# Two FFN ends summed on TensorE, ones matmuls on TensorE, and linear logits for the second FFN, in a macaron block on one Trainium2 core

## The chip, the core and the metric

The kernel runs on one core of one Trainium2 chip. The metric is the device time of one execution in microseconds, as the median of three runs. The core has five engines that run their own instruction streams and meet at semaphores: TensorE (PE), VectorE (DVE), ScalarE (ACT), GpSimd (POOL) and SyncE (SP), the last of which issues only transfers. Transfers run on 16 DMA engines.

## The reference

`x` is 4 sequences of 512 tokens with 128 channels, 2048 tokens in float32. Cut to what matters:

```python
x = x + 0.5 * ffn(layernorm(x))
x = x + attn(layernorm(x))
x = x + 0.5 * ffn(layernorm(x))

def attn(x):                       # a scan over tokens, doubling its reach
    q, v = split(x @ attn_W + attn_b)
    n = 1
    while n < t:                   # 9 steps
        prev = concat([identity] * n, q[:, :t - n])
        f = concat([prev, q]) @ freq_W + freq_b
        z = concat([sin(f), cos(f)]) @ out_W + out_b
        q = z / (max(abs(z)) + EPS)
        n *= 2
    return (q * v) @ proj_W + proj_b

def ffn(x):                        # 8 experts, each takes its 256 best tokens
    xn = x * rsqrt(mean(x * x) + EPS) * norm_weight
    probs = softmax(xn @ router_w.T + router_b)
    gates, idx = top_k(probs.T, 256)
    ye = gelu(xn[idx] @ fc1_w.T + fc1_b) @ fc2_w.T + fc2_b
    out = zeros.at[idx].add(ye * gates)
    gate_sums = zeros.at[idx].add(gates)
    return out / maximum(gate_sums, 1e-9)
```

## The kernel before

Tokens lie on the 128 partitions in 16 tiles (`xres`, tile `g` holds 128 tokens x 128 channels); four tiles are a batch, one sequence. The whole program is written out engine by engine in `build`, and each engine runs its block in the order written. There is no scheduler.

**First FFN.** SP issues the loads one behind the other (L342 to L364): the router, the four batches of `x` (L345), the four batches of `x` transposed into `tok_t` (L347), the constants (L348 to L350), and the weights of the attention. DVE takes mean and variance of each tile (`token_stats`, L637 and L640) and inverse roots by a polynomial (`inverse_root`, L647 to L659, ten small instructions on 16 or 8 tiles at once). PE makes the logits in `logit_tiles` (L1001, 16 matmuls of 8 columns); each float32 matmul stands in the trace as two records. DVE and ACT make the softmax (L686 to L712), ACT, POOL and DVE spread the probabilities out in `prob_wide`, and PE transposes them into the PSUM tensor `quad` (L1034). Seven rounds of a search follow, in which DVE (L725) and ACT (L536) each compare one half of the tokens with a candidate threshold, then the ranks, and the list `token_i` of each expert's tokens.

**Experts.** POOL gathers the rows of all eight experts (L469, 16 indirect transfers), and then scatters the results of all eight (L481, 16 indirect transfers) into two accumulators in DRAM, `acc0` for even and `acc1` for odd experts. Between them, expert by expert, PE transposes the rows (`take`, L1078), multiplies by the first weights (`fc1`, L1087), ACT applies gelu (L558), PE multiplies by the second (`fc2`, L1101), and DVE adds the bias and gates the result (L835, L839). PE's order is `take(e+1)`, `fc1(e)`, `fc2(e-1)`. A scatter of expert e waits for L839 of that expert.

**End of an FFN.** SP reads both accumulators back into `acc_sb`, 256 KB a batch (`read_back`, L383): all four batches of `acc0` once the last even scatter has landed, then all four of `acc1` once the last odd one has. DVE adds `acc0` times half the inverse of the gates' sum onto `xres` ahead (`residual_ahead`), and `acc1` batch by batch (`residual`, both L856, one tile each). In the first FFN the new statistics follow for each batch, then the inverse roots for half the tiles, and DVE and ACT normalise them (L666, L505). In the second FFN SP stores each batch when it is complete (L398).

**Attention.** PE transposes the normalised tiles (L988), ACT copies them to `tok_t` (L583), PE makes q and v (L1158), ACT adds their biases (L588, L590), and the scan begins: 9 steps x 4 batches = 36 units, each of which PE enters with `phases` (L1134, L1137) and leaves with `scanned` (L1173, L1178) and `back` (L1190). A unit waits for ACT's sines (L605, L607), which wait for DVE's fractions (L911, L914). After the last unit DVE multiplies q by v (L956), PE projects (`projected`, L1218, with the bias in L1220), DVE adds the result onto `xres` (L961) and takes the statistics again.

**Second FFN.** PE transposes `xres` (L988), ACT copies (L516), PE makes the logits (L1001), and from L686 on it is the code of the first.

## Time and profile before

| | |
|---|---|
| median of 3 runs | 345.61 us (345.60, 345.61, 347.97) |
| the profiled execution | 346.5 us |
| its span, first to last instruction | 344.7 us |
| PE busy | 217.6 us (63%) |
| DVE busy | 210.6 us (61%) |
| ACT busy | 151.5 us (44%) |
| POOL busy | 116.2 us (34%) |
| mean granted TensorE clock | 0.81 of full |

The profile is of one execution. The time of that execution is 1.8 us above its span, which lies around the span, and 0.9 us above the median. Times in the trace are microseconds from the start of the span. A granted clock of 1.00 is 2.4 GHz and one of 0.50 is 1.2 GHz. The clock is recorded when it changes; the column shows 1.00 ahead of the first record.

### The profile page before, as it was taken

To read this page: it belongs to the slowest core of one execution; us is meant where nothing else is said; L and a number is where in the kernel's file an instruction comes from. 1 tells how busy PE (TensorE), PEld (TensorE's weight loads), DVE (VectorE), ACT (ScalarE), POOL (GpSimd) and SP (SyncE) were. 2 spreads that over 40 slices of the span, in tenths; PEclk is the share of its full clock that TensorE was granted. 3 is DMA by queue.
4 is the path that set the end of the run, shared out by engine and by line. 5 is a ranking of instruction groups with operands and counts; after the bars stand their busy time and mean duration, and the time that the engine had idled before them with its cause. 6 is when DMAs were issued, how large, how long until landed. Compare 5 with 4: busy or idle time off the path is not lost.

```text
span 344.7 us, 5409 instructions
## 1 busy us (share of the span) xinstructions
PE 217.6 (63%) x1746; PEld 166.8 (48%) x1746; DVE 210.6 (61%) x744; ACT 151.5 (44%) x341; POOL 116.2 (34%) x124
## 2 busy tenths in 40 slices
PE   0840134999500668999999999998740217999100
PEld 0840023899400334666666666666730115999000
DVE  4559773234225954888888888889658781333155
ACT  1035322443300367777777787773246231443000
POOL 2289707778840000000000000000087027778810
PEclk9995555899955599999999999999665555999755
DMA  7883952213463000000000000000003002223367
GB/s 188 277 370 128 343 208 52 58 51 36 36 146 122 0 1 2 2 0 2 2 2 0 2 2 2 0 2 2 1 0 130 0 9 57 59 46 35 36 156 224
DMA packets 14934, 24.02 MB, mean 70 GB/s; under 512 B 3008, under 2 KB 8896, under 8 KB 14400
## 3 DMA queue, kind: packets, MB, share of 16 engines
q1 hardware_dynamic: 9600, 15.20, 13.4%
q0 software_dynamic: 5312, 8.52, 11.4%
q8 instruction: 14, 0.23, 0.3%
q14 instruction: 8, 0.07, 0.1%
HBM read 14.15 MB, written 9.57 MB: 69 GB/s over the span
## 4 chain that ended last, share of the span: by engine, by line
PE 50%; DVE 23%; DMA 9%; POOL 7%; issue 6%; ACT 3%; SPq 1%; POOLq 1%; DVEq 0%
PE quad L1087 7%; POOL acc L481 7%; PE quad L1134 6%; PE bank L1190 6%; PE quad L1173 5%; PE pair L1173 5%; PE pair L1101 5%; DVE compared L725 5%; PE quad L1137 4%; DMA acc<-y_gated,token_i 4%; PE pair L1001 4%; DVE xres L856 3%; PE quad L1034 2%; DMA acc_sb<-acc 2%; DMA tok_t<-in_x_t 2%
## 5 line engine op out<-in xcount | busy, mean ns | idle before, releaser
L445 POOL COPY prob_wide<-normed 128x512 f32<-128x512 f32 x2 | 1.3, 662 | 154.4 <-DVE normed L701 154.4
L481 POOL DMA_INDIRECT acc<-y_gated,token_i x32 | 45.2, 1414 | 9.8 <-issue 9.1
L558 ACT ACTIVATE hidden<-quad,weights 128x256 f32<-128x256 f32 x64 | 26.9, 471 | 42.8 <-PE quad L1087 42.5
L469 POOL DMA_INDIRECT taken<-rows,token_i x32 | 30.5, 954 | 36.9 <-DVE token_i L816 27.7
L1087 PE MATMUL quad<-taken_t,weights 128*128 128x256 f32 x128 | 35.1, 422 | 1.6 <-DVE taken_t L827 1.3
L856 DVE SCALAR_TENSOR_TENSOR xres<-acc_sb,gate_sum,xres 128x128 f32<-128x128 f32 x64 | 17.9, 347 | 26.1 <-DMA acc_sb<-acc 25.7
L1101 PEld LDWEIGHTS pair<-weights,hidden 128*128 128x128 f32 x256 | 30.8, 192 | 0.7
L1101 PE MATMUL pair<-weights,hidden 128*128 128x128 f32 x256 | 30.8, 275 | 0.0
L835 DVE TENSOR_TENSOR y_sum<-pair,fc_bias 128x256 f32<-128x256 f32 x16 | 6.8, 425 | 38.0 <-PE pair L1101 38.0
L1087 PEld LDWEIGHTS quad<-taken_t,weights 128*128 128x128 f32 x128 | 25.8, 213 | 6.6 <-DVE taken_t L827 3.2
L911 DVE SCALAR_TENSOR_TENSOR frac<-turns,phase 128x256 f32<-128x256 f32 x36 | 15.3, 425 | 17.6 <-ACT turns L574 17.2
L571 ACT ACTIVATE phase<-quad,freq_col 128x256 f32<-128x256 f32 x36 | 17.1, 474 | 17.7 <-PE quad L1137 17.7
L457 POOL TENSOR_SCALAR normed<-xres,mv,newton 128x128 f32<-128x128 f32 x32 | 24.8, 783 | 0.0
L1190 PE MATMUL bank<-cf,q_tok 128*128 128x128 f32 x144 | 23.7, 287 | 0.0
L1134 PE MATMUL quad<-q,freq_sb 128*64 128x256 f32 x144 | 23.5, 404 | 0.0
L600 ACT ACTIVATE q<-bank 128x512 f32<-128x512 f32 x36 | 20.9, 581 | 4.3 <-PE bank L1190 4.3
L1137 PE MATMUL quad<-q,freq_sb 128*64 128x256 f32 x144 | 21.7, 379 | 0.0
L1173 PE MATMUL quad<-out_w_sb,waves 64*128 64x128 f32 x288 | 20.9, 285 | 1.0 <-ACT waves L607 1.0
L1173 PEld LDWEIGHTS quad<-out_w_sb,waves 64*128 64x128 f32 x288 | 17.5, 187 | 8.0 <-ACT waves L607 8.0
L1173 PE MATMUL pair<-out_w_sb,waves 64*128 64x128 f32 x288 | 20.9, 285 | 0.6 <-ACT waves L607 0.6
L1173 PEld LDWEIGHTS pair<-out_w_sb,waves 64*128 64x128 f32 x288 | 17.5, 187 | 7.3 <-ACT waves L607 7.3
L988 PE MATMUL bank<-cf,normed 128*128 128x128 f32 x16 | 3.2, 352 | 27.6 <-DVE normed L666 27.4
(169 smaller groups left out, 441.5 us busy)
## 6 DMA issues: line engine op xcount, KB each, us to landing
weights<-in_blob SPq DMA_DIRECT2D x8, 514.0 KB, 8.5
acc<-acc_sb POOLq DMA_DIRECT2D x4, 1024.0 KB, 7.5
acc_sb<-acc SPq DMA_DIRECT2D x16, 256.0 KB, 4.2
rows<-normed SPq DMA_DIRECT2D x4, 544.0 KB, 2.7
xres<-in_x SPq DMA_DIRECT2D x4, 256.0 KB, 4.1
tok_t<-in_x_t SPq DMA_DIRECT2D x4, 256.0 KB, 6.1
out<-xres SPq DMA_DIRECT2D x4, 256.0 KB, 2.3
fc_bias<-in_fc_b SPq DMA_DIRECT2D x1, 512.0 KB, 5.4
```

The costliest lines, as they stand in the source:

```text
L457: ins = nc.gpsimd.tensor_scalar(normed[:, g, 0:C], xres[:, g, :], mv[:, g, 0:1], newton[:, 1, g:g + 1], ALU.subtract, ALU.mult)
L469: nc.gpsimd.indirect_dma_start(out=taken[:, e, c, :], out_offset=None, in_=rows_dram[k], in_offset=bass.IndirectOffsetOnAxis(ap=token_i[:, ...
L481: nc.gpsimd.indirect_dma_start(out=acc_dram[k][e % 2], out_offset=bass.IndirectOffsetOnAxis(ap=token_i[:, n:n + 1], axis=0), in_=y_gated[: ...
L558: ins = nc.scalar.activation(hidden[:, e % 2, ft, :], quad[:, 2 * (e % 2) + half, t * CAP:(t + 1) * CAP], ACT.Gelu, bias=weights[:, e, FF ...
L600: nc.scalar.activation(q[:, b, PAD:PAD + SEQ], bank[b % 2][:, :], ACT.Copy).then_inc(a_q, 1)
L856: ins = nc.vector.scalar_tensor_tensor(xres[:, g, :], acc_sb[:, par, g, :], gate_sum[:, g:g + 1], xres[:, g, :], ALU.mult, ALU.add)
L1087: ins = nc.tensor.matmul(quad[:, 2 * (e % 2) + ft // 2, (ft % 2) * CAP:(ft % 2 + 1) * CAP], weights[:, e, ft * P:(ft + 1) * P], taken_t[:, ...
L1101: ins = nc.tensor.matmul(bank[2 + e % 2][:, c * P:(c + 1) * P], hidden[:, e % 2, ft, c * P:(c + 1) * P], weights[:, e, FF + ft * C:FF + (f ...
L1134: nc.tensor.matmul(quad[half * NF:(half + 1) * NF, b % 2, 0:HALF], freq_sb[:, 1, :], q[:, b, PAD + half * HALF:PAD + (half + 1) * HALF], s ...
L1137: ins = nc.tensor.matmul(quad[half * NF:(half + 1) * NF, b % 2, 0:HALF], freq_sb[:, 0, :], q[:, b, PAD + half * HALF - shift:PAD + (half + ...
L1173: nc.tensor.matmul(z_ps[:, half, t * P:(t + 1) * P], waves[rows, b % 2, wave, t * P:(t + 1) * P], out_w_sb[rows, wave, :], start=t == 0 an ...
L1190: ins = nc.tensor.transpose(bank[b % 2][:, t * P:(t + 1) * P], q_tok[:, b % 2, t, :], ident)
```

## The change

It has two halves, made together.

*Ones matmuls, load order, linear logits.* `keep_warm(n)` issues n matmuls of a tile of ones by 512 columns of ones, bfloat16, into a PSUM bank that nobody reads. It stands at the start (4, then 8), after the first logits (22), in the middle of the first FFN's end (8) and after the projection (28). The loads of `x` and of its transpose are interleaved. The second FFN's logits are no longer made from the new `x`: the router is linear, so the kernel adds the router's product with the old normalised x (`old_logits`, two times 8 tiles, made on PE beside the q and v matmuls, scaled by DVE into `lin_pre`) and the router's product with the projection, for which `proj_w_sb` gets eight more columns (one small matmul in the first FFN). So the transposes of `xres`, their copies and L1001 fall away in the second FFN. The projection is added to `xres` in PSUM by an identity matmul (`residual_in`), its bias by DVE ahead of the scan (`add_bias`, 4 instructions), the statistics read PSUM, and ACT copies the sum back to `xres` in six pieces.

*Sums on PE.* At the end of both FFNs PE adds x (identity x `xres`, 4 matmuls of 512 columns) and both accumulators (`add_acc`, 32 matmuls of 128 columns, whose stationary operand is the accumulator's scale on a diagonal, `diag`) in `quad`. ACT makes `diag` with 16 activations behind the gelus of expert 1. DVE takes the statistics from PSUM, ACT copies x back. The read-backs of batches 2 and 3 of `acc0` now stand behind those of batches 0 and 1 of `acc1`.

```diff
+            load_x(0)
+            load_x(1)
+            load_x_t(0)
+            load_x(2)
+            load_x_t(1)
+            load_x(3)
+            load_x_t(2)
+            load_x_t(3)
...
                 sp.wait_ge(f["acc0"], acc_done(EXPERTS // 2))
-                for b in range(BATCHES):
+                read_back(0, 0)
+                read_back(0, 1)
+
+                sp.wait_ge(f["acc1"], acc_done(EXPERTS // 2))
+                read_back(1, 0)
+                read_back(1, 1)
+                for b in (2, 3):
                     read_back(0, b)
-
-                sp.wait_ge(f["acc1"], acc_done(EXPERTS // 2))
-                for b in range(BATCHES):
                     read_back(1, b)
...
+                    if e == 1:
+
+                        act.wait_ge(f["gate"], k + 1)
+                        for g in range(TILES):
+                            ins = nc.scalar.activation(diag[:, g, :], ident, ACT.Copy, scale=gate_sum[:, g:g + 1])
+                        ins.then_inc(f["diag"], 1)
...
+            def keep_warm(times):
+
+                for n in range(times):
+                    nc.tensor.matmul(bank[1], ones3[:, :],
+                                     ones3[:, :].rearrange("p (a m) -> p a m", a=1).to_broadcast([P, TPB, P]),
+                                     start=True, stop=True)
...
+                def add_acc(par, b):
+
+                    pe.wait_ge(s_back[par][b], 16 * (k + 1))
+                    for t in range(TPB):
+                        g = b * TPB + t
+                        ins = nc.tensor.matmul(quad[:, b, t * C:(t + 1) * C], diag[:, g, :], acc_sb[:, par, g, :],
+                                               start=False, stop=par == 1 and t == TPB - 1, skip_group_check=True)
+                    if par:
+                        ins.then_inc(f["sum_ps"], 1)
+
+                pe.wait_ge(f["hid"], 2 * EXPERTS)
+                for b in range(BATCHES):
+                    nc.tensor.matmul(quad[:, b, :], ident, xres[:, b * TPB:(b + 1) * TPB, :],
+                                     start=True, stop=False, skip_group_check=True)
+                pe.wait_ge(f["diag"], k + 1)
+                add_acc(0, 0)
+                add_acc(0, 1)
+                add_acc(1, 0)
+                add_acc(1, 1)
+                if k == 0:
+                    keep_warm(8)
+                for b in (2, 3):
+                    add_acc(0, b)
+                    add_acc(1, b)
...
+            def old_logits(half):
+
+                ps = old_ps[half]
+                pe.wait_ge(a_norm_t, 2 * half + 2)
+                if half == 0:
+                    pe.wait_ge(a_qv, 1)
+                for n in range(TILES // 2):
+                    g = half * TILES // 2 + n
+                    ins = nc.tensor.matmul(ps[:, n * EXPERTS:(n + 1) * EXPERTS],
+                                           tok_t[:, g // TPB, g % TPB * P:(g % TPB + 1) * P], router_c[:, :],
+                                           start=True, stop=True)
+                ins.then_inc(a_old_ps, 1)
...
+            pe.wait_ge(a_gated, 2)
+            back(3, u - 1, first=True)
             projected(0)
+            residual_in(4)
+            residual_in(5)
             projected(1)
-            back(3, u - 1)
             projected(2)
             projected(3)
+            keep_warm(28)
             ffn_pe(1)
```

PE from the last experts' `fc2` of the first FFN to the first sines' matmul of the attention, before (L988 transposes, L1158 makes q and v, L1134 and L1137 are `phases`):

```order
L1101 MATMUL pair<-weights,hidden 128x128 x16
L988 MATMUL bank<-cf,normed 128x128 x8
L1158 MATMUL pair<-tok_t,attn_w_sb 128x512 x2
L1158 MATMUL quad<-tok_t,attn_w_sb 128x512 x2
L988 MATMUL bank<-cf,normed 128x128 x8
L1134 MATMUL quad<-q,freq_sb 64x256 x2
L1137 MATMUL quad<-q,freq_sb 64x256 x2
```

The same place on PE with the change (L1236 is the identity on x, L1229 `add_acc`, L1095 the ones, L1281 `old_logits`):

```order
L1206 MATMUL pair<-weights,hidden 128x128 x16
L1236 MATMUL quad<-xres,cf 128x512 x4
L1229 MATMUL quad<-acc_sb,diag 128x128 x16
L1095 MATMUL bank<-ones 128x512 x8
L1229 MATMUL quad<-acc_sb,diag 128x128 x16
L1089 MATMUL bank<-cf,normed 128x128 x8
L1302 MATMUL pair<-tok_t,attn_w_sb 128x512 x2
L1302 MATMUL quad<-tok_t,attn_w_sb 128x512 x2
L1281 MATMUL pair<-router_c,tok_t 128x8 x8
L1089 MATMUL bank<-cf,normed 128x128 x8
```

All 32 sums of the four batches now stand ahead of the first transposes of the attention, and the first `old_logits` between the q and v matmuls and the second transposes.

PE at the end of the scan, from `back` of the last unit to the transposes of the probabilities, before (`projected` of batches 0 and 1 stands ahead of these rows):

```order
L1190 MATMUL bank<-cf,q_tok 128x128 x4
L1218 MATMUL quad<-proj_w_sb,gated 128x128 x4
L1220 MATMUL quad<-bias,ones 128x512
L1218 MATMUL quad<-proj_w_sb,gated 128x128 x4
L1220 MATMUL quad<-bias,ones 128x512
L988 MATMUL bank<-cf,xres 128x128 x8
L1001 MATMUL pair<-router_c,tok_t 128x8 x8
L988 MATMUL bank<-cf,xres 128x128 x8
L1001 MATMUL pair<-router_c,tok_t 128x8 x8
L1034 MATMUL quad<-cf,prob_wide 128x128 x16
```

The same place with the change (L1360 is `residual_in`, L1336 `back`, L1369 `projected`):

```order
L1336 MATMUL bank<-cf,q_tok 128x128 x4
L1360 MATMUL quad<-xres,cf 128x3x128 x3
L1336 MATMUL bank<-cf,q_tok 128x128 x4
L1369 MATMUL quad<-proj_w_sb,gated 128x136 x4
L1360 MATMUL pair<-xres,cf 128x2x128 x2
L1369 MATMUL quad<-proj_w_sb,gated 128x136 x8
L1369 MATMUL pair<-proj_w_sb,gated 128x136 x4
L1095 MATMUL bank<-ones 128x512 x28
L1133 MATMUL quad<-cf,prob_wide 128x128 x16
```

The second transposes and logits of the second FFN are gone, and 28 ones matmuls stand where they stood.

## Rows read from the trace of the kernel before

**Rows 1.** Chain that ended last, its start: start, us, what.

```profile
3.05 5.50 DMA tok_t<-in_x_t
```

**Rows 2.** Timeline, start: start, us, engine, line, tiles, count, idle before.

```profile
8.69 6.96 PE L1001 MATMUL pair<-router_c,tok_t 128*128 128x8 f32 x32 [5.14 <-DMA tok_t<-in_x_t]
...
15.76 0.29 DVE L686 TENSOR_TENSOR logits<-pair,newton 128x128 f32<-128x128 f32 x1 [2.75 <-PE pair L1001]
...
19.11 3.61 PE L1034 MATMUL quad<-cf,prob_wide 128*128 128x128 f32 x16 [3.46 <-ACT prob_wide L526]
...
22.99 1.11 ACT L536 ACTIVATE signs<-quad,cand_neg 128x1024 bf16<-128x1024 f32 x1
```

**Rows 3.** Page, part 6: KB each, median us from issue to landing.

```profile
tok_t<-in_x_t SPq DMA_DIRECT2D x4, 256.0 KB, 6.1
```

**Rows 4.** Windows: stretch, us, busy PE, PEld, DVE, ACT, POOL, granted clock, DMA share, GB/s.

```profile
60.00:65.00 5.00, 4.85 (x19) 3.75 (x18) 0.91 (x2) 2.12 (x6) 3.78 (x5) 0.65 0.22 52
244.00:245.00 1.00, 0.75 (x6) 0.51 (x4) 0.86 (x5) 1.00 (x2) 0.00 (x0) 0.71 0.00 0
254.00:255.00 1.00, 1.00 (x7) 0.90 (x5) 0.96 (x3) 0.00 (x0) 1.00 (x2) 0.67 0.00 0
```

**Rows 5.** Timeline, experts of the first FFN; the second row is the chain's.

```profile
63.94 1.70 ACT L558 ACTIVATE hidden<-quad,weights 128x256 f32<-128x256 f32 x4 [1.99 <-PE quad L1087]
...
72.23 1.78 PE pair L1101 x16
...
81.97 0.48 DVE L839 TENSOR_SCALAR y_gated<-y_sum,taken 128x128 f32<-128x128 f32 x2
...
84.71 1.55 POOL L481 DMA_INDIRECT acc<-y_gated,token_i  x1 [0.30 <-issue]
```

**Rows 6.** Landing of the scatters L481, and the chain past the last one.

```profile
DMA to landing us min/median/max: 2.2/3.3/6.4
...
97.68 6.23 DMA acc<-y_gated,token_i
103.92 3.28 DMA acc_sb<-acc
```

**Rows 7.** Timeline, end of the first FFN to the scan; the last row is the chain's.

```profile
107.23 1.14 DVE L856 SCALAR_TENSOR_TENSOR xres<-acc_sb,gate_sum,xres 128x128 f32<-128x128 f32 x4 [3.51 <-DMA acc_sb<-acc]
108.40 0.87 DVE L637 BATCH_NORM_STATS2 stats<-xres 128x6 f32<-128x128 f32 x4
...
114.10 0.17 DVE L659 SCALAR_TENSOR_TENSOR shift_by<-mv,newton 128x8 f32<-128x8 f32 x1
...
114.30 1.65 ACT L505 ACTIVATE normed<-xres,shift_by,newton 128x128 f32<-128x128 f32 x4 [25.19 <-DVE shift_by L659]
...
117.11 3.78 PE L1158 MATMUL pair<-tok_t,attn_w_sb 128*128 128x512 f32 x4
...
135.98 1.09 PE pair L1173 x16
```

**Rows 8.** Timeline, end of the scan to the search of the second FFN.

```profile
230.84 1.16 PE L1173 MATMUL pair<-out_w_sb,waves 64*128 64x128 f32 x16 [0.56 <-ACT waves L607]
...
239.84 0.39 PE L1220 MATMUL quad<-bias,ones 3*128 3x512 bf16 x1
...
241.50 1.95 PE L1001 MATMUL pair<-router_c,tok_t 128*128 128x8 f32 x16 [0.25 <-ACT tok_t L516]
...
248.32 0.29 DVE L686 TENSOR_TENSOR logits<-pair,newton 128x128 f32<-128x128 f32 x1 [2.48 <-PE pair L1001]
248.64 0.29 DVE L691 TENSOR_TENSOR logits<-logits,router_bias 128x128 f32<-128x128 f32 x1
...
251.57 3.45 PE L1034 MATMUL quad<-cf,prob_wide 128*128 128x128 f32 x16 [3.36 <-ACT prob_wide L526]
...
255.29 1.11 ACT L536 ACTIVATE signs<-quad,cand_neg 128x1024 bf16<-128x1024 f32 x1
```

**Rows 9.** Timeline, last sums of DVE in the second FFN.

```profile
337.30 4.67 DVE L856 SCALAR_TENSOR_TENSOR xres<-acc_sb,gate_sum,xres 128x128 f32<-128x128 f32 x16 [1.78 <-DMA acc_sb<-acc]
```

More of the change, by code:

```diff
@@ L263, in build @@
             "normed": "Pool: half of the tiles are normalised",
-            "raw_ps": "PE: a batch of the residual stream transposed, in PSUM",
-            "raw_t": "ACT: the same in tok_t",
             "logit": "PE: a batch's logits in PSUM",
@@ L303, in build @@
             "acc1": "Pool: the same of odd experts",
-            "res": "DVE: a batch of the residual stream is complete",
-        }
-        ffn = [{n: sem(f"s{k}_{n}") for n in ffn_signals} for k in range(2)]
+            "gate": "DVE: half the inverse of each token's sum of gates",
+            "diag": "ACT: the same on the diagonals of `diag`",
+            "sum_ps": "PE: x and both accumulators of a batch are added, in PSUM",
+        }
+        once = {n: sem(f"s_{n}") for n in ONCE}
+        ffn = [{n: once[n] if n in once else sem(f"s{k}_{n}") for n in ffn_signals} for k in range(2)]
+        a_stat = sem("a_stat")
+        a_x = sem("a_x")
+        s_res = [sem(f"s_res{n}") for n in range(2)]
+        s_lin_rb = sem("s_lin_rb")
+        s_lin = sem("s_lin")
+        a_biased = sem("a_biased")
+        a_old_ps = sem("a_old_ps")
+        a_old = sem("a_old")
+        a_read = sem("a_read")
         a_shift = sem("a_shift")
@@ L328, in build, with proj_ps @@
         own_tiles = TILES - SIGN_TILES
+        def proj_ps(n):
+            first, end = GROUPS[n]
+            whole = quad[:, n, :] if n < 4 else pair[:, n - 4, :]
+            return whole[:, 0:(end - first) * WIDE].rearrange("p (t w) -> p t w", w=WIDE)
         def acc_done(experts):
@@ L513, in ffn_act @@
                 if k:
[L514 to L517 removed]
+                    for n, (first, end) in enumerate(GROUPS):
+                        act.wait_ge(a_read, 1 if n < 4 else 2)
+                        nc.scalar.activation(xres[:, first:end, :], proj_ps(n)[:, :, 0:C], ACT.Copy).then_inc(a_res, 1)
+                act.wait_ge(f["centred"], k + 1)
                 nc.scalar.activation(expd[:, :, :], logits[:, :, :], ACT.Exp).then_inc(f["exp"], 1)
@@ new lines, in gate, with group_stats @@
+                nc.vector.tensor_tensor(gated[:, b, :], whole, v[:, b, :], ALU.mult).then_inc(a_gated, 1)
+            def group_stats(n):
+                first, end = GROUPS[n]
+                dve.wait_ge(a_proj, n + 1)
+                for g in range(first, end):
+                    chain.mark(nc.vector.bn_stats(stats[:, g, :], proj_ps(n)[:, g - first, 0:C]))
+                chain.wait()
+                for g in range(first, end):
+                    chain.mark(nc.vector.bn_aggr(mv[:, g, :], stats[:, g, :]))
```

320 lines of the change are left out of this document (192 added, 128 removed).

## The prediction

> **What bounds the kernel now.** I read the chain of waits first, then the timeline at each place the change touches, and the windows for the granted clock. No one engine bounds the kernel. The chain runs in five stretches, and what is gained in a stretch is gained at its end.
>
> The start: the transposed x lands at 8.55 [rows 1], PE's logits L1001 take 6.96 us for 32 records, DVE goes on at 15.76, the transposes L1034 take 3.61 us and ACT's first comparison starts at 22.99 [rows 2]. L1001 runs at 0.217 us a record, against 1.95 / 16 = 0.122 us in the second FFN [rows 8]: the start runs at the 1.2 GHz level, although the clock column shows 1.00 there.
>
> The experts: POOL's transfers are back to back and end the stretch. DVE has y of expert 4 at 82.45, its scatter starts at 84.71, so PE has a slack of 2.3 us [rows 5].
>
> The FFN's end: the last scatter lands 6.23 us after it starts, where the median is 3.3, while the four read-backs of `acc0` travel with it. `acc1` is back 3.28 us later [rows 6]. Then DVE needs 107.23 to 114.27 for two batches and the roots, and the same again for the other two, before the scan can start [rows 7].
>
> The scan itself is untouched. Its end: from 230.84 DVE and PE take turns, the logits reach DVE at 248.32 and ACT compares from 255.29 [rows 8]. The last stretch is DVE's 4.67 us and the stores [rows 9].
>
> **Prices on PE.** A float32 record of 128 columns costs 1.78 / 16 = 0.11 us at the upper level [rows 5] and 3.61 / 16 = 0.226 at the lower [rows 2]. So `add_acc` of a batch (4 matmuls, 8 records) costs 0.9 us or 1.8 us. Float32 of 512 columns costs 3.78 / 4, some 0.9 us, a record at the lower level [rows 7], and half of that at the upper. A ones matmul is one bfloat16 pass: no row has it back to back. From below it is half the float32 price, 0.22 us; from above L1220's whole 0.39 us [rows 8]. I take 0.22 (0.43 at the lower level), since L1220's row contains the depth of the array.
>
> When the clock moves: it rose at about 254.7, 3.1 us after the transposes of 251.57 began [rows 4, 8]; in 60 to 65 PE was busy 4.85 of 5 us and the level rose only for the last third [rows 4]. It never rose in the 7 us of L1001 at the start [rows 2], and it fell at 244.7, 3.2 us after L1001 of 241.50 began, with PE busy most of that time [rows 4, 8]. [...]
>
> **Start.** The twelve ones matmuls and the router's matmul fill PE from about 1 to 7 us, so the first logits run at 0.122 us. The fourth batch of the transpose keeps its place in the queue: issued near 4.5, it lands near 11.1 [rows 3]. x's last batch goes from fourth to sixth place among the loads of x, at 0.85 us a place (from the sixth load of the queue at 8.55 to the ninth near 11.1) about 9.4. DVE's statistics (1.25 us) and roots (2.1 us) then end near 12.9, and L686's successor starts at 13.3 instead of 15.76. But the logits are 8-column work, so I expect the level to fall at 10 or 11. The 22 ones behind them then start at 13.3 at the lower level: 4 us of 0.43, then 12.7 x 0.22 = 2.8, ends near 20.1. They outlast the probabilities (ready 3.4 us after L686, at 16.7), so PE is late there; its 16 transposes run at the upper level, 2.0 us, to 22.1. ACT starts 0.6 us earlier. **Gain 0.6.** If the level holds: 13.3, ones to 17.0, transposes to 19.1, gain 3.7. If it rises only 6 us into the ones: a loss of 0.5.
>
> **Experts.** ACT's 16 activations stand behind expert 1's gelus, which end at 65.64. Nearest is L505, a 128x128 scale from SBUF: 1.65 us for 4, 0.39 apart [rows 7], so 6.3 us. From below, gelu's 0.42 for twice the columns [rows 5] allows 0.25 each, 4 us. Queued behind them are the gelus of expert 2: they end at 73.6 and `fc2(2)`, which started at 72.23, ends 1.0 us late. All later y are late by that, under the slack of 2.3. **Cost 0.** With more than 0.47 us each the slack would be gone. PE's two small matmuls for the linear part, DVE's two 8-column copies and POOL's one small product lie in idle time; the identity matmuls on x (8 records, 3.4 us) lie under POOL's last scatters.
>
> **Read-backs.** With 0.5 MB instead of 1 MB beside the last scatter I give back half its excess: (6.23 - 3.3) / 2 = 1.4 us earlier [rows 6], between 0 and 2.9. The two transfers moved behind arrive before PE reaches them (6 transfers, about 0.75 us apart).
>
> **End of the first FFN.** So `acc1`'s first batch is there at 105.8. PE has just spent 3.6 us on `acc0` from 101.5, so the level should rise near 106. Sums: 107.0, 107.9, eight ones to 109.6, batches 2 and 3 at 111.4 and 113.2. DVE: statistics of two batches (1.25 each), roots 2.05: 111.7 (before 114.27); normalising 1.1; two batches; roots to 117.35 (before 124.54). PE is now the later one: first transposes 113.3, q and v 114.7 to 118.1, `old_logits` 16 x 0.122 = 2.0 to 120.1, transposes, `phases` to 122.4, q and v to 126.1, `phases(1)` 127.3, `old_logits` again 129.3, `scanned(0)`, `phases(2)`, and `scanned(1)` at 131.9 where it stood at 135.98 [rows 7]. DVE's four bias additions (0.68 each) fall into its wait for the second unit. **Gain 4.0**, of which 1.4 is the read-back; the two `old_logits` cost 3.9 of what would else be there. At the lower level up to the q and v matmuls `scanned(1)` comes at 133.7: gain 2.2.
>
> **End of the scan.** The first `residual_in` fits PE's wait before 230.84. DVE: q*v of batch 0, the norm of batch 3 to 234.3, two more q*v; PE's `back(3)` at 235.0; four `projected` (1.15 us each for 8 records of 136 columns) and 0.9 for two identities end at 241.2. The last group's statistics, `new_logits` and the roots end at 245.1; L686's successor starts 3.2 us before 248.32. The 28 ones end at 241.2 + 6.2 = 247.4, ahead of the probabilities at 248.4, and hold the level, so the transposes take 2.0 and not 3.45 us. ACT starts 4.4 us earlier. **Gain 4.4.** With ones of 0.39 us they would end at 252.1 and leave 0.8.
>
> **Last stretch.** The 1.4 us of the read-back counts again: `acc1` at 335.9. Its first sum at the lower level, five at the upper, 1.8 + 4.5 = 6.3, then DVE's copy 0.7 and, as before, 2.7 us from the last result (337.30 + 4.67) to the span's end: 345.6 instead of 344.7, with a hole or two less 0.2. **Cost 0.7.** All six at 1.8 us: cost 5.5. All at 0.9: nothing.
>
> **Sum.** 0.6 + 4.0 + 4.4 - 0.7 = 8.3. The profiled execution took 346.5 us with 1.8 us around its span, so 338.2; it lies 0.9 above the median of 345.6, so **337.3 us**.
>
> **A rule that speaks against it.** L686 reads PSUM and L691 reads SBUF, both 128x128: 0.29 and 0.29 us [rows 8]. The Trainium skill, "VectorE: DVE Perf Modes", section on the errata of SBUF sources, gives VectorE a fixed 120 cycles for a PSUM source against 58 for an SBUF one. By that, as an estimate, each of the 32 statistics that now read PSUM would cost 0.065 us more, and the sum would be 6.2; the trace has no difference at this size, so my sum takes none.
>
> **Rivals.**
> - *The level holds at the start.* For it: ones end at 7 and batches come in short bursts. Against it: the fall at 244.7. Gain 11.4: 334.2 us. Chance 0.22.
> - *No earlier landing of the last scatter.* If its 6.23 us come from other scatters and not the read-backs, 2.8 us go: 340.1 us. Chance 0.15.
> - *PE's sums stay at the lower level in both ends.* For it: PE idles some 8 us before. Against it: 3.6 us of `acc0` sums come first. 0.6 + 2.2 + 4.4 - 5.5 = 1.7: 343.9 us, no change. Chance 0.12.
> - *Statistics from PSUM cost more.* DVE's other 128-column work on these tiles, L856, takes 1.14 / 4 against the statistics' 0.87 / 4 [rows 7]; were they to cost as much, 32 x 0.07 = 2.2 us, in two ends: 339.5 us. Against it: 0.29 on both sides above. It is what that rule would do. Chance 0.04.
> - *Slower: the ones never lift the level, and long trains of them only block PE.* The place is PE before the probabilities' transposes. Start: 22 x 0.43 = 9.5 us from 13.3, transposes 3.6: -3.5. End of the scan: 12 us from 241.2, transposes 3.5: -1.7. With 2.2 and -5.5 for the sums: 8.5 slower, 354.1 us. It decides from where 28 ones last beyond 7.2 us. Against it: the scan leaves the level up. Chance 0.03.
>
> **Numbers.** The forecast itself has 0.44. The range is 332.5 to 342.5: below, the held level and some more of the read-back; above, the lost read-back with a piece of the lower level. About 1% is what a measurement of this kernel can tell from no change (342.2 to 349.1). Faster 0.87, same 0.10, slower 0.03.
>
> **What would show it.** Right: L1001's successor at 0.12 us a record in its first batches; the last even and odd scatters landing in under 5 us; ACT's `diag` near 6.3 us with POOL still back to back; `scanned(1)` near 132; the clock at 1.00 from the scan to the transposes. Wrong: a POOL wait for y in the experts, a clock of 0.50 after 106 or after 336, ones that outlast the probabilities in the second FFN, or a fall of the clock at `old_logits` that reaches the q and v matmuls, which I price at 2 us and have left in the range.

## The result and the profile after

| | before | after |
|---|---|---|
| median, us | 346.0 (4 runs, 345.6 to 347.97) | 336.58 (4 runs, 334.85 to 337.08) |
| profiled execution / its span | 346.5 / 344.7 | 337.08 / 335.3 |

The ratio is 0.9708, 95% interval 0.9656 to 0.9759: 2.9% faster, 0.7 us below the forecast of 337.3. The forecast gain was 8.3 us from a median of 345.6; measured are 9.4 us from one of 346.0. The medians told below leave out executions over 1.5% above the fastest of their kernel: one of `e10`, one of `e11` and two of `e12`, whose profile is of such a one. The page of the changed kernel:

```profile
PE 254.2 (76%) x1956; PEld 188.9 (56%) x1956; DVE 196.3 (59%) x692; ACT 161.4 (48%) x378; POOL 116.5 (35%) x125
PEclk9696555899975999999999999999985557999969
```

The chain still passes from engine to engine, so I read it by stretches. Each row of this table is the distance between two starts in the timeline of the profiled run: ACT's first comparison, the first gather, the last scatter, the second unit of the scan, the last unit, ACT's first comparison of the second FFN, its last scatter, the end of the span. Each column is one profile. The columns after the second are experiments told below (sums: the change's second half alone, `add_acc` on PE and the new order of the read-backs; first: the rest alone; old rb: old order of the read-backs; no ones; end: the 28 ones and the first 12 alone; late: GpSimd's setup moved; held: level held at the start).

```
us                      before  after   sums  first old rb no ones   end   late   held
start                    22.99  22.73  23.40  23.49  22.62  21.88  22.03  22.91  20.80
search                   28.87  28.36  27.13  27.44  28.67  29.32  27.30  27.03  28.75
experts, first FFN       45.82  45.77  45.78  45.82  45.77  45.76  45.77  45.78  45.81
end of the first FFN     38.23  34.57  32.23  40.28  37.70  32.26  31.80  31.59  31.69
scan                     94.93  94.90  95.06  94.91  95.72  94.91  94.91  94.91  94.91
end of the scan          24.45  19.10  24.30  19.08  19.08  20.79  19.10  19.09  19.07
second FFN               72.25  72.25  72.57  72.26  72.25  72.84  72.26  72.34  72.34
last stretch             17.16  17.62  17.53  16.62  19.89  16.74  17.43  16.75  17.33
```

Of the 9.4 us, 0.26 come from the start, 0.5 from the search, 3.66 from the end of the first FFN and 5.35 from the end of the scan; the last stretch costs 0.46.

The start, timeline of the changed kernel, against [rows 2]:

```profile
3.34 3.57 PE L1095 MATMUL bank<-ones 128*128 128x512 bf16 x8
7.73 2.22 PE L1106 MATMUL pair<-router_c,tok_t 128*128 128x8 f32 x16 [0.82 <-DMA tok_t<-in_x_t]
10.82 3.58 PE L1106 MATMUL pair<-router_c,tok_t 128*128 128x8 f32 x16 [0.87 <-DMA tok_t<-in_x_t]
14.26 6.46 PE L1095 MATMUL bank<-ones 128*128 128x512 bf16 x22
14.52 0.29 DVE L759 TENSOR_TENSOR logits<-pair,newton 128x128 f32<-128x128 f32 x1 [0.92 <-PE pair L1106]
20.55 1.91 PE L1133 MATMUL quad<-cf,prob_wide 128*128 128x128 f32 x16
22.73 1.11 ACT L589 ACTIVATE signs<-quad,cand_neg 128x1024 bf16<-128x1024 f32 x1
```

The first 16 records take 0.139 us each, the last 16 take 0.224: the level fell from 2.4 to 1.2 GHz during the logits. The 22 ones begin at that lower level and end at 20.7, behind the probabilities. The windows have the edges. The third word from the end of a row is the granted clock, and twice this less one is the share of the stretch at the upper level, so the level falls at 10.6 and rises at 17.4, 109.6 and 324.6:

```profile
10.00:11.00 1.00, 0.18 (x1) 0.18 (x2) 0.97 (x6) 0.00 (x0) 0.00 (x0) 0.79 1.09 348
11.00:17.00 6.00, 6.00 (x23) 4.27 (x24) 4.19 (x23) 0.31 (x1) 2.39 (x4) 0.50 0.74 159
17.00:18.00 1.00, 1.00 (x5) 0.39 (x4) 0.93 (x4) 0.91 (x2) 0.80 (x2) 0.79 1.06 400
109.00:110.00 1.00, 1.00 (x5) 0.44 (x4) 0.90 (x8) 0.60 (x1) 0.00 (x0) 0.71 0.01 2
324.00:325.00 1.00, 0.76 (x4) 0.47 (x3) 0.00 (x0) 0.00 (x0) 0.00 (x0) 0.69 0.99 336
```

Experts and end of the first FFN, timeline, against [rows 5 to 7]:

```profile
64.26 4.77 ACT L619 ACTIVATE diag<-cf,gate_sum 128x128 f32<-128x128 f32 x16
70.80 1.39 PE L1206 MATMUL pair<-weights,hidden 128*128 128x128 f32 x11
100.09 3.76 PE L1229 MATMUL quad<-acc_sb,diag 128*128 128x128 f32 x16 [7.41 <-DMA acc_sb<-acc]
101.39 3.50 SPq L427 DMA_DIRECT2D acc_sb<-acc  x6
104.46 3.86 PE L1229 MATMUL quad<-acc_sb,diag 128*128 128x128 f32 x16 [0.61 <-DMA acc_sb<-acc]
106.57 0.89 DVE L957 BATCH_NORM_STATS2 stats<-quad 128x6 f32<-128x128 f32 x4 [16.04 <-PE quad L1229]
108.11 2.62 PE L1095 MATMUL bank<-ones 128*128 128x512 bf16 x8
110.57 3.73 PE L1229 MATMUL quad<-acc_sb,diag 128*128 128x128 f32 x32
131.43 1.16 PE L1319 MATMUL pair<-out_w_sb,waves 64*128 64x128 f32 x16
```

`diag` is 0.30 us apiece and `fc2(2)` starts on time (the row of 70.80 shows 11 of its 16 records; all 16 take 1.95 us). SP issues the read-backs of `acc1` at 101.39, 4.53 after the last scatter's start at 96.86 (6.24 before). Batches 0 and 1 of both accumulators are summed at the lower level, which ends at 109.6 in the middle of the eight ones.

The end of the scan and the last stretch, timeline, against [rows 8, 9]:

```profile
226.33 1.16 PE L1319 MATMUL pair<-out_w_sb,waves 64*128 64x128 f32 x16
...
235.54 6.21 PE L1095 MATMUL bank<-ones 128*128 128x512 bf16 x28
239.93 0.29 DVE L766 TENSOR_TENSOR logits<-lin_pre,newton 128x128 f32<-128x128 f32 x1
243.19 1.97 PE L1133 MATMUL quad<-cf,prob_wide 128*128 128x128 f32 x16 [1.44 <-ACT prob_wide L579]
245.43 1.11 ACT L589 ACTIVATE signs<-quad,cand_neg 128x1024 bf16<-128x1024 f32 x1
...
321.01 3.75 PE L1229 MATMUL quad<-acc_sb,diag 128*128 128x128 f32 x16 [7.91 <-DMA acc_sb<-acc]
325.23 2.94 PE L1229 MATMUL quad<-acc_sb,diag 128*128 128x128 f32 x24 [0.47 <-DMA acc_sb<-acc]
328.88 2.94 PE L1229 MATMUL quad<-acc_sb,diag 128*128 128x128 f32 x24 [0.71 <-DMA acc_sb<-acc]
```

The 28 ones take 0.22 us each and end 1.4 us before the probabilities; the transposes behind them take 1.97 and not 3.45 us.

### The profile page after: what moved, and what is told of

Its sections match the earlier page's. It is cut to its first block, busy times and chain, and to the rows that moved or that the text cites. A ratio compares the mean times of both kernels' runs of the same rounds, so it can differ in the third digit from the quotient of the medians.

```text
span 335.3 us, 5813 instructions
## 1 busy us (share of the span) xinstructions
PE 254.2 (76%) x1956; PEld 188.9 (56%) x1956; DVE 196.3 (59%) x692; ACT 161.4 (48%) x378; POOL 116.5 (35%) x125
## 4 chain that ended last, share of the span: by engine, by line
PE 51%; DVE 17%; POOL 11%; DMA 9%; issue 7%; ACT 2%; SPq 1%; POOLq 1%; DVEq 0%
POOL acc L534 9%; PE quad L1264 6%; PE bank L1336 6%; PE quad L1319 6%; PE pair L1319 6%; DVE compared L802 5%; PE quad L1267 5%; PE quad L1192 4%; PE pair L1206 3%; PE quad L1229 3%; DMA acc<-y_gated,token_i 3%; PE bank L1095 3%; DMA acc_sb<-acc 3%; DMA tok_t<-in_x_t 2%; DMA taken<-rows,token_i 2%
## 5 line engine op out<-in xcount | busy, mean ns | idle before, releaser
L611 ACT ACTIVATE hidden<-quad,weights 128x256 f32<-128x256 f32 x64 | 26.1, 470 | 33.8 <-PE quad L1192 33.5
L1192 PE MATMUL quad<-taken_t,weights 128*128 128x256 f32 x128 | 34.1, 414 | 1.4 <-DVE taken_t L907 1.2
L1229 PE MATMUL quad<-acc_sb,diag 128*128 128x128 f32 x128 | 21.0, 335 | 17.1 <-DMA acc_sb<-acc 17.1
L1229 PEld LDWEIGHTS quad<-acc_sb,diag 128*128 128x128 f32 x128 | 19.8, 244 | 19.6 <-issue 16.9
L1336 PE MATMUL bank<-cf,q_tok 128*128 128x128 f32 x144 | 23.6, 286 | 0.4 <-DVE gated L1051 0.4
L1095 PE MATMUL bank<-ones 128*128 128x512 bf16 x70 | 20.7, 461 | 1.1 <-POOL ones L482 1.1
```

Source lines behind the costliest of these rows:

```text
L611: ins = nc.scalar.activation(hidden[:, e % 2, ft, :], quad[:, 2 * (e % 2) + half, t * CAP:(t + 1) * CAP], ACT.Gelu, bias=weights[:, e, FF ...
L1095: nc.tensor.matmul(bank[1], ones3[:, :], ones3[:, :].rearrange("p (a m) -> p a m", a=1).to_broadcast([P, TPB, P]), start=True, stop=True)
L1192: ins = nc.tensor.matmul(quad[:, 2 * (e % 2) + ft // 2, (ft % 2) * CAP:(ft % 2 + 1) * CAP], weights[:, e, ft * P:(ft + 1) * P], taken_t[:, ...
L1229: ins = nc.tensor.matmul(quad[:, b, t * C:(t + 1) * C], diag[:, g, :], acc_sb[:, par, g, :], start=False, stop=par == 1 and t == TPB - 1, ...
L1336: ins = nc.tensor.transpose(bank[b % 2][:, t * P:(t + 1) * P], q_tok[:, b % 2, t, :], ident)
```

## The experiments

### Each half alone

`e1_sums_only`: the kernel before with the second half of the change, the new order of the read-backs included (its lines are left out here).

```diff
+                add_acc(0, 0); add_acc(0, 1); add_acc(1, 0); add_acc(1, 1)
+                for b in (2, 3): add_acc(0, b); add_acc(1, b)
-            residual_ahead(0, (0, 1))
-                    residual(0, b)
```

> The kernel before with the second half of the change alone: x and both accumulators are summed by PE through the diagonal tiles, with the new order of the read-backs; no ones, old loads, old logits. Theory (the prediction's ledger): the read-back gains 1.7 us in each FFN and the summing on PE 4 to 5 more at the first FFN's end, since here no linear logits stand between the q and v matmuls and the scan; scanned(1) near 129.5 to 130.5, 5.5 to 6.5 earlier than before; end of the scan unchanged; last stretch between -1 and +0.5. Time 339 to 341 us. Rival (the sums pay only together with the ones, which lift the level): scanned(1) near 133, last stretch 3 to 5 us worse as all sums run at the lower level, time 345 to 347 us.

339.82 us (ratio 0.9794, 0.9756 to 0.9832). The second unit of the scan stands at 128.54. The end of the first FFN is 6.0 us shorter than before. Of the other stretches only the search, 1.7 us shorter, moved by more than 0.5. So the theory holds and the sums need no ones; what the sums give and what the order gives is not told apart here.

`e2_first_half`: the changed kernel with DVE's additions and the order of the read-backs as before (the lines of the read-backs are left out here). The eight ones stand behind PE's wait for the first read-back of `acc1`.

```diff
-                add_acc(0, 0); add_acc(0, 1); add_acc(1, 0); add_acc(1, 1)
+            residual_ahead(0, (0, 1))
+                    residual(0, b)
```

> The changed kernel with DVE adding x and both accumulators as before, in the old order of the read-backs; ones, new loads and linear logits stay (the eight ones of the first FFN stand after PE's wait for the first read-back of acc1). Theory: 0.3 at the start, 0.5 in the search rounds, 4 to 5.4 at the end of the scan; the two passes of linear logits, 3.8 us of PE, are partly hidden behind DVE in the first FFN's end and cost 1 to 2 there. Time 341 to 343 us; with e1 the gains add up to the whole (9.4) within 1.5 us. Rival (the scan's end gained 5.3 only because the sums had moved to PE): L766's successor less than 3 us earlier relative to scanned(3), time over 344 us.

342.34 us (0.9877, 0.9838 to 0.9916). The end of the scan is worth the same 5.37 us without PE's sums; the rival falls. The end of the first FFN is 2.05 longer than before. Its timeline has PE waiting for DVE, and at the lower level behind the wait:

```profile
114.17 1.94 PE L1088 MATMUL bank<-cf,normed 128*128 128x128 f32 x8 [4.48 <-DVE normed L718]
```

In that stretch -6.0 and +2.05 make -3.95, against -3.66 measured for both. Over the whole kernel the halves gain 2.1% and 1.2% by their ratios, together 3.3%, against 2.9% for both: the difference is within the intervals. Both profiles have a search of 27.1 to 27.4 us instead of 28.4 or more, to which I come below.

### The order of the read-backs

`e3_old_readback`:

```diff
-                read_back(0, 0); read_back(0, 1)
+                for b in range(BATCHES): read_back(0, b)
                 sp.wait_ge(f["acc1"], acc_done(EXPERTS // 2))
```

> The changed kernel with the old order of the read-backs (all four of acc0, then all four of acc1). Theory (1 MB beside the last scatter delays it, 0.5 MB does so half as much): the last scatter lands 1.5 to 2 us later in both FFNs (6.0 to 6.5 us after its start instead of 4.5), time +2.5 to +3.5 us: 339 to 340 us. Rival (the landing varies by itself, the order does nothing): the last scatter lands within 0.5 us of the changed kernel's, time within 1 us of 336.6.

342.02 us (0.9836, 0.9766 to 0.9905). The last scatter lands 6.27 us after its start in the first FFN and 5.95 in the second, against 4.53 and 4.27: the rival falls. But the price is more than 3 us: 5.4 between the medians, 4.4 by the ratios. The four runs fall in two pairs, 339.4 and 340.5, 343.6 and 343.8, and the profile is of the upper pair. Its timeline shows the rest:

```profile
100.73 3.75 PE L1226 MATMUL quad<-acc_sb,diag 128*128 128x128 f32 x16 [8.08 <-DMA acc_sb<-acc]
106.59 3.78 PE L1226 MATMUL quad<-acc_sb,diag 128*128 128x128 f32 x16 [2.11 <-DMA acc_sb<-acc]
```

PE now waits 2.11 us between `acc0` and `acc1` (0.61 after the change), the lower level lasts that much longer, and in the last stretch 48 records take 7.26 us where two groups of 24 took 2.94 each. The end of the first FFN is 3.1 us longer and the last stretch 2.3, of which the landing is 1.7 each, and the level falls once more from 133.1 to 136.5, where the scan loses 0.8. So in this profile a later landing costs more than itself.

This run and `e2` have the same loads, linear logits and order of the read-backs. They differ in who adds, PE here and DVE there, and in the place of the eight ones. Their medians, 342.02 and 342.34, and their intervals do not tell them apart: PE's sums are 2.6 us better in the end of the first FFN (37.70 against 40.28) and 3.3 worse in the last stretch (19.89 against 16.62). So with the old order the sums on PE bring nothing. DVE's additions in the new order were not run, and how much of the gain of `e1` they would reach stays open.

### The ones

`e4_no_ones` makes the loop of `keep_warm` empty.

> The changed kernel without any matmul of ones. Theory: at the start the first logits fall back to 0.217 us a record, L759 1 to 1.5 us later, but the probabilities' transposes no longer wait for 22 ones, so ACT's first comparison moves by less than 0.6 either way; first FFN's end: the eight ones cost 2.6 us of PE and the level is up without them from the identity and q, v matmuls, so 0 to 1 us is won or lost; end of the scan: the level falls during the logits, the transposes take 3.5 us and not 1.97, 1.5 lost. Time 337.5 to 339 us. Rival (the ones are what the change lives on): each of the three places loses 1.5 to 3 us, time 342 to 345 us.

336.66 us (0.9715, 0.9649 to 0.978), under the range of the theory: all 70 matmuls of ones together are worth nothing that can be measured. Place by place it is not so. Timeline:

```profile
7.44 7.06 PE L1106 MATMUL pair<-router_c,tok_t 128*128 128x8 f32 x32 [3.89 <-DMA tok_t<-in_x_t]
...
104.50 6.22 PE L1229 MATMUL quad<-acc_sb,diag 128*128 128x128 f32 x48 [0.41 <-DMA acc_sb<-acc]
...
240.98 3.67 PE L1133 MATMUL quad<-cf,prob_wide 128*128 128x128 f32 x16 [7.48 <-ACT prob_wide L579]
```

Start: ACT's comparison is 0.85 earlier without them. One start is not like the next: it came at 22.6 to 24.0 in the four profiles with the 22 ones (the changed kernel, `e2`, `e3`, `e8`) and at 21.6 to 22.9 in the five with the new loads and without them (`e4`, `e5`, `e6`, `e9`, `e10`), 1.2 us between the means. First FFN's end: 2.3 earlier; 48 records take 6.22 us, against 9.84 with the eight ones in their middle (104.46 to 114.30). End of the scan: 1.7 later, since the transposes take 3.67 us. The search took 0.96 longer, the second FFN's 0.6. The linear logits, with the sum in PSUM that comes with them, are therefore worth 24.45 - 20.79 = 3.66 us at the end of the scan. And in the first FFN's end this kernel (32.26) equals the sums alone with no linear logits (32.23): from the first transposes to the second unit it takes 17.3 us against 16.4, so the two passes cost 0.9 there, covered by sums that were 0.9 earlier.

`e5_end_ones` keeps the first 12 and the last 28:

```diff
-                    keep_warm(22)
...
-                if k == 0:
-                    keep_warm(8)
```

> The changed kernel without the 22 ones behind the first logits and without the eight in the middle of the first FFN's sums; the first twelve and the 28 at the end of the scan stay. Theory from the run without any ones: the 22 and the eight each stand in front of PE's real work, the 28 stand beside DVE's. So the start and the first FFN's end are as there (ACT's first comparison near 21.8, scanned(1) near 129.2) and the step from the last scanned to ACT's comparison is as in the changed kernel (19.1 us and not 20.8): 1.7 less than without any ones, 334.5 to 335.5 us. Rival (what the ones at the start and in the middle cost is given back by the level later on): 336 to 337.5 us.

333.13 us (0.9608, 0.9566 to 0.965), under the range of the theory; in the profile the stretches are as it said, and 2 us more are a short search (27.30 against 29.32). The first 12 ones bought nothing here:

```profile
7.97 6.98 PE L1106 MATMUL pair<-router_c,tok_t 128*128 128x8 f32 x32 [2.31 <-DMA tok_t<-in_x_t]
```

`e6_ones_ahead`: `keep_warm(30)` ahead of `add_acc(0, 0)` in both FFNs, on top of `e5`.

> As the run with the end's ones alone, with 30 ones between PE's identity matmuls on x and the first sums of both FFNs, where PE is idle for 7.6 to 8 us. Theory (the sums' lower level, which lasts until 4 to 5 us after they begin, costs little since only the first sum of acc1 stands on the path): the level stays at 1.00 from the experts to the sums, all batches of sums take 0.9 us, DVE's first statistics come 0.3 to 0.8 earlier and the last stretch is 0 to 0.5 shorter: 331.8 to 333 us. Rival A (the lower level of the sums is worth what the prediction gave it, 1.8 in the first FFN and more in the second): 329.5 to 331 us. Rival B (the ones outlast the landing of acc0, or the level falls in spite of them): 334 us or more.

333.81 us (0.9634, 0.9596 to 0.9672): no gain, and no loss that can be told. The theory missed in the level, which did not stay. In the first FFN `acc0` is summed twice as fast, but that only makes PE wait for `acc1`, and the level falls in this wait:

```profile
97.81 2.05 PE L1228 MATMUL quad<-acc_sb,diag 128*128 128x128 f32 x16 [1.56 <-DMA acc_sb<-acc]
102.05 7.17 PE L1228 MATMUL quad<-acc_sb,diag 128*128 128x128 f32 x48 [2.19 <-DMA acc_sb<-acc]
```

In the second FFN the clock stays at 1.00 through all sums (from 279.4 to 330.6), and the last stretch takes 17.26 us against 17.40 in `e5`: there the lower level of the first sums costs next to nothing.

`e7_hold_start`, on top of `e5`:

```diff
                         logit_tiles(b)
+                        keep_warm(2 if b < 3 else 14)
```

> As the run with the end's ones alone, with two ones behind each of the first three batches of the first logits and 14 behind the last. Theory (the level falls during the first logits because 8-column matmuls do not hold it; wide ones between them do): the clock stays at 1.00, all 32 records take 0.12 to 0.14 us, DVE goes on near 13.4, the probabilities' transposes take 2.0 and not 3.6, ACT's first comparison comes near 19 to 20 instead of 21.8; of these 2 to 3 us one or so is lost again in the search rounds to GpSimd's setup: 332.5 to 334 us. Rival (two ones do not hold it): the level falls near 10.4 as before, the ones take 0.43 us each, ACT's first comparison comes at 22 to 25, 335 to 338 us.

334.82 us (0.9683, 0.9628 to 0.9738), the rival: the level falls near 10.4 again, where PE begins to wait 1.75 us for the third batch of x, and 8 records take 1.88 us.

```profile
12.20 1.88 PE L1106 MATMUL pair<-router_c,tok_t 128*128 128x8 f32 x8 [1.75 <-DMA tok_t<-in_x_t]
```

`e11_hold_more`: the same with 6, 6, 6 and 14.

> As the run with the end's ones alone, with six ones behind each of the first three batches of the first logits and 14 behind the last: PE has no idle time from the first logits to the end of the ones. Theory (PE's waits for the loads, 1.75 us in the run with two ones, let the level fall there, and ones that fill them hold it): the level stays at 1.00, the logits end by 14, the ones by 17.2, the transposes take 2.0 and ACT's first comparison comes at 19.5 to 21, 1 to 2.5 earlier than with the end's ones alone (22.0). Rival (the level falls at 10 to 11 whatever stands there, as in both runs so far): the ones behind it take 0.43 us each, DVE's first logits come at 17 to 19, ACT's first comparison at 24 to 26, time 2 to 4 us above the run with the end's ones alone.

332.51 us (0.9594, 0.9538 to 0.965), which is not told apart from `e5`. The level was held, and the comparison is the earliest of all; yet the first gather, at 49.55, is no earlier than in `e5` (49.33):

```profile
14.18 0.95 PE L1106 MATMUL pair<-router_c,tok_t 128*128 128x8 f32 x8
14.99 3.18 PE L1095 MATMUL bank<-ones 128*128 128x512 bf16 x14
18.59 1.94 PE L1133 MATMUL quad<-cf,prob_wide 128*128 128x128 f32 x16 [0.42 <-ACT prob_wide L579]
20.80 1.11 ACT L589 ACTIVATE signs<-quad,cand_neg 128x1024 bf16<-128x1024 f32 x1
...
49.55 1.09 POOL L522 DMA_INDIRECT taken<-rows,token_i  x1 [8.24 <-DVE token_i L893]
```

### Where the start's gain goes

The search takes 26.5 us in the second FFN before and after, and 27.1 to 29.3 in the first as long as GpSimd's setup of the attention stands there. In the profile of `e11`:

```profile
31.59 1.03 POOL L455 COPY q<-ident_col 128x1024 f32<-128x1024 f32 x1
31.56 1.07 DVE L808 SCALAR_TENSOR_TENSOR enough<-sign_sum,passing_more 128x1 bf16<-128x1 f32 x1
32.56 0.15 DVE L812 SCALAR_TENSOR_TENSOR found<-pair,found 128x1 f32<-128x1 f32 x1
34.77 0.16 DVE L808 SCALAR_TENSOR_TENSOR enough<-sign_sum,passing_more 128x1 bf16<-128x1 f32 x1
35.48 0.66 DVE L826 TENSOR_TENSOR cand<-prefix,ci 128x1 int32<-128x1 int32 x1
```

The same operation on one column takes 1.07 us beside a GpSimd copy and 0.16 without; L812, whose other source is in PSUM, stays at 0.15. That is what the Trainium skill, "SBUF — State Buffer", section "SBUF: two separate sides", says: a VectorE operation with two sources in SBUF and a GpSimd operation that reads SBUF exclude each other for the whole instruction.

This accounts for the difference. In each of the fourteen profiles I take the time by which DVE's instructions in the first search are longer than the same ones in the second. It lies between 0.04 and 2.4 us (2.4 before, 1.8 in the changed kernel, 2.2 in `e11`, 0.6 in `e5`), and the first search is longer than the second by that, within 0.4 us. `e9_late_setup`, on top of `e5`:

```diff
             wide_and_normed(0)
-            attention_setup(chain)
+            nc.gpsimd.tensor_scalar(lin_rb[:, :], ...)
...
                 for e in range(EXPERTS):
                     scatter(f, k, e)
+                if k == 0:
+                    attention_setup(chain)
```

> As the run with the end's ones alone, with GpSimd's setup of the attention (all but lin_rb; some 9 us of elementwise work) moved from the first search rounds to behind the last scatter of the first FFN. Theory (this setup collides with DVE, which takes 0.70 and 0.80 us for single-column operations of 0.16 us beside it; that is where the start's gain was lost): each round of the search takes 2.25 to 2.35 us, the first gather starts 27.0 to 27.4 us after ACT's first comparison instead of 28.4 to 29.3, and the last scatter is 1.3 to 2 us earlier; behind it the setup lies in DVE's wait for the sums. Time 1.3 to 2 us under the run with the end's ones alone: 333 to 334 us. Rival (the slow rounds come from elsewhere, or the setup only collides with the statistics instead): no difference over 0.5 us.

332.10 us (0.9574, 0.9542 to 0.9605). The search takes 27.03 us. The setup now runs from 96.69 to 106.63, in DVE's wait, and the end of the first FFN is no longer than in `e5`:

```profile
96.69 1.64 POOL L455 COPY q<-ident_col 128x1024 f32<-128x1024 f32 x1
```

Against `e5`'s median this is 1.0 us, less than expected, as `e5`'s profiled search was a short one; all six runs lie among those of `e5` (331.1 to 334.7), so a gain in time is not shown. The start came 0.9 us later in this profile, and the first gather with it at 49.94.

`e10_late_setup_ones` joins `e6` and `e9`.

> The last two together: GpSimd's setup behind the last scatter, ones ahead of the sums, the end's ones alone else. If both gains stand and add up: 0.3 to 1.2 us under the run with the late setup (332.1 there), 331 to 331.8 us, and the spread of its runs is small, as with the late setup. If PE's sums are fed later because GpSimd's setup, DVE's statistics and the read-backs now meet: 332 to 333 us.

333.43 us (0.9611, 0.9573 to 0.9649), no gain over `e9`, although its search took 26.7 us in the profiled run.

`e12_hold_and_late` joins `e11` and `e9`.

> The run that held the level at the start (six ones behind each of the first three batches of logits, 14 behind the last) together with the late setup of GpSimd. There the level was held and ACT's first comparison came at 20.8, 1.2 earlier than with the end's ones alone, and the search gave it all back (first gather 28.75 us after the comparison). Theory (the setup's collisions take what the start gains, whatever wins it): with the setup gone from the search the first gather comes 27.0 to 27.3 after the comparison, near 48, and the gain shows in the time: 330.3 to 331.5 us, under both parents (333.0 and 332.1). Rival (the first gather is held by something else that comes at the same time in all runs, as the rows written to HBM or the weights): first gather at 49.3 or later, 332 to 333 us.

332.22 us (0.9572, 0.9536 to 0.9608), as `e9`, so the time is in the rival's range. Only the search and the start are read from its profile: the search took 26.58 us, the shortest in the first FFN. But the start was late:

```profile
8.56 1.39 PE L1107 MATMUL pair<-router_c,tok_t 128*128 128x8 f32 x8 [2.21 <-DMA tok_t<-in_x_t]
9.81 2.72 PE L1096 MATMUL bank<-ones 128*128 128x512 bf16 x6
```

The first batch of x came 0.76 us later than in `e11`. The six ones behind it took 0.45 us each and not 0.24, and the last batch of logits, behind 18 ones, began at 16.61 and not at 14.18. ACT's comparison came at 23.23: ones between the logits won 1.2 us against `e5` in one run and lost 1.2 in the other, of which the landing explains a part. The first gather came at 49.81, where the rival had put it, but not held by something that is always there at that time: it came at 48.48 in `e10` and 26.6 to 27.0 us after the comparison in all three runs with the late setup. The search's part of the theory holds, the time's does not.

### The slack of the experts

`e8_diag_twice`, the changed kernel with

```diff
+                        for g in range(TILES):
+                            nc.scalar.activation(spare[:, g, :], ident, ACT.Copy, scale=gate_sum[:, g:g + 1])
```

> The changed kernel with 16 more activations of the same size ahead of those of diag (into a tile that nobody reads), so ACT has 32 behind expert 1's gelus, some 9.5 us instead of 4.8. Theory (the prediction's: up to 7.5 us they hide under the slack of 2.3 us of the scatters): gelu of expert 2 ends near 75.5, y of the later experts 2 us behind what the scatters need, POOL waits for y once and the last scatter of both FFNs comes 1 to 2.5 us later: 338.5 to 341.5 us. Rival (PE catches up between the experts, the slack is larger than I took it for): POOL still back to back, time within 0.7 us of 336.6.

343.51 us (0.9898, 0.985 to 0.9947): 6.9 slower, more than expected. Timeline:

```profile
68.95 4.76 ACT L622 ACTIVATE diag<-cf,gate_sum 128x128 f32<-128x128 f32 x16
74.57 3.75 PE L1209 MATMUL pair<-weights,hidden 128*128 128x128 f32 x16 [3.60 <-ACT hidden L612]
80.06 1.61 POOL L535 DMA_INDIRECT acc<-y_gated,token_i  x1 [3.18 <-DVE y_gated L922]
```

`fc2(2)` comes 3.77 us late (74.57 against 70.80) and then takes 3.75 us and not 1.95, as the level fell while PE waited. `fc1(3)` behind it is slower too, so y of expert 3 is ready at 84.29, 6.7 us later than in the changed kernel (77.60). The stretch of the experts is 49.9 us against 45.8. The slack exists, but it is not the whole time from y to its scatter: a scatter that had waited began some 0.75 us behind its y in both places where POOL waited. In the changed kernel the shortest time from y to a scatter is 2.55 us, which leaves 1.8; in the kernel before the 2.3 us of [rows 5] leave 1.5. By this estimate half as many activations more (2.4 us) would have begun to cost.

## Why the prediction was right

The time came out 0.7 us below the forecast and well inside the range. The chain of five stretches and most of the mechanisms were as said; that the sum is so near is partly luck, as errors of 2 to 3 us inside the first FFN's end cancel. By steps:

- **Start** (0.6; measured 0.26, in a start that varies by over 1 us between profiles of the same code). The fall of the level at 10.6 in the logits was as said, and so were the price of ones (0.22 and 0.43 us) and transposes at the upper level behind them. Mis-sized was the start of L686's successor, 14.52 and not 13.3: the third batch of x came at 10.8, so that 16 records and not 8 ran at the lower level. Missed: without the ones ACT would have started 0.85 sooner, so the ones there cost 0.85 of the 1.11 us that `e4` has over the kernel before.
- **Experts** (cost 0; measured 0). 4.77 us and not 6.3. The slack under it was taken too large, 2.3 for 1.5 us, as the doubled activations showed, and the prediction did not see that a wait of PE also costs it the level.
- **Read-backs** (1.4; measured 1.7 in the first FFN and 2.1 in the second). Undoing the order alone costs 4.4 to 5.4 us, so this is about half of the whole gain. The step was right in its mechanism, and too small: it counted the landing and not the longer lower level that goes with a longer wait between the accumulators in `e3`.
- **End of the first FFN** (4.0; measured 3.66). Two errors cancel. The level rose at 109.6 and not at 106 (a clock of 0.50 after 106 was one of the signs of being wrong), and without the eight ones this stretch is 2.3 us shorter, a price that the prediction did not give them; against this the two linear logits cost 0.9 and not 3.9, as the time from the first transposes to the second unit shows (`e4` against `e1`). That the rest lies in PE's waits for ACT and DVE is my reading.
- **End of the scan** (4.4; measured 5.35). Logits 3.88 earlier and not 3.2: PE's projection ended at 235.5, where 236.7 was due after the earlier gains. The transposes were 1.97 us as said. The linear logits are worth 3.66 and the 28 ones 1.7.
- **Last stretch** (cost 0.7; measured 0.46), with one more batch of sums at the lower level than planned and shorter waits. Kernels with DVE's additions take 16.6 to 17.2 us here, those with PE's sums in the new order 16.7 to 17.6: the sums bring nothing in the second FFN. With all six sums at the lower level the prediction's own terms give a cost of some 5.2 us, not 5.5.
- **Search**: no term for it; 0.5 us, and 27.1 to 29.3 us from kernel to kernel. It is an effect of when GpSimd's setup meets DVE, and part of what the medians of two kernels differ by.

One reading was off by little: in the kernel before the level fell at 244.4, by the window of [rows 4], and not at 244.7.

Of the rivals, the held level at the start did not come; `e11_hold_more` shows what it gives where it comes (the comparison 2.2 us earlier than before, not 3.7; of the 1.2 us that it won over `e5` nothing was left at the first gather). The last scatter did land earlier, and no ones made the kernel slower as a whole. The statistics from PSUM take 0.89 us for four against 0.87 from SBUF [rows 7], so the sum of 6.2 by the rule on PSUM sources was not what happened. The sums at the lower level in both FFNs came half true: the first 16 to 32 records of each.

## What to carry to other kernels

Fill an idle engine only where another engine ends later: the 28 ones beside DVE's statistics paid 1.7 us, the same matmuls in front of PE's own work cost 0.85 and 2.3. When a step is made earlier, look for what it then meets before counting it: in `e11` what the start had won went in collisions with GpSimd's setup. Moving that setup shortens the search to 26.6 to 27.0 us; the time of that version, 332.1 us, is 4.3% under before, but not clear of `e5`. Transfers that are not needed first should not travel with the one that everything waits for: their order was worth 4.4 to 5.4 of 9.4 us. And try the cheap part of a change alone: with the old order, moving the sums to PE brought nothing, and the new order with DVE's sums was never run.

## What was not expected of the hardware

- A DVE operation of one column with both sources in SBUF took up to 1.07 us instead of 0.16 beside a GpSimd copy of 1.03 us; with a source in PSUM it stayed at 0.15.
- The last scatter lands 5.9 to 6.4 us after its start with four read-backs of 256 KB beside it (six values in three kernels), and 4.1 to 4.65 us with two (22 values in eleven kernels).
- TensorE's clock fell to 1.2 GHz in waits of 2.2 and 3.6 us behind stretches of work at 2.4 GHz (`e6`, `e8`), and in the changed kernel among the 8-column matmuls with waits of 0.8 us. With six wide matmuls behind each batch it held in `e11` and fell at 9.1 us in `e12`, with the same code there and after a wait of 2.2 us for the first batch. In the first FFN's sums it rose 9.5 us after they began in the changed kernel, and 5.0 and 5.4 us after in `e5` and `e4`; in the second FFN of the changed kernel it rose after 3.6 us. What decides this stays open.
